# The attention's residual loaded by a transfer of its own, its bias added in eight pieces

## What was changed

The residual `r` is loaded from HBM by two transfers of its own, issued behind those of `xn`. GpSimd adds the bias to it in place, in eight pieces of 4 sequences: three ahead of the first power, two between the powers, three behind the first two fetches. The waits for `r_base` on ScalarE and on VectorE's normalisation go; the first addition of VectorE onto `r` waits for all eight instead.

```diff
+BASE_PIECES = 8
             for (lo, hi), name in zip(parts, ("h_in", "h_rest")):
                 sp.dma_start(xn[0:PATCHES, lo:hi, :], h_dram[lo:hi].rearrange("b n d -> n b d")).then_inc(q[name], 16)
                 sp.dma_start(xn[PATCHES:N, lo:hi, :], txt[lo:hi].rearrange("b n d -> n b d")).then_inc(q[name], 16)
+            sp.dma_start(r[0:PATCHES, :, :], h_dram.rearrange("b n d -> n b d")).then_inc(q["r_in"], 16)
+            sp.dma_start(r[PATCHES:N, :, :], txt.rearrange("b n d -> n b d")).then_inc(q["r_in"], 16)
...
             begin(0)
-            act.wait_ge(q["r_base"], 2)
             act.wait_ge(q["shift_ok"], 1)
...
+            PIECE = B // BASE_PIECES
+
+            def base(n):
+                at = r[:, PIECE * n:PIECE * n + PIECE, :]
+                nc.gpsimd.tensor_tensor(at, at, bias[:, :].unsqueeze(1).to_broadcast([N, PIECE, D]),
+                                        ALU.add).then_inc(q["r_base"], 1)
             pool.wait_ge(q["bias_w"], 1)
-            for (lo, hi), name in zip(parts, ("h_in", "h_rest")):
-                pool.wait_ge(q[name], 32)
-                nc.gpsimd.tensor_tensor(r[:, lo:hi, :], xn[:, lo:hi, :],
-                                        bias[:, :].unsqueeze(1).to_broadcast([N, hi - lo, D]),
-                                        ALU.add).then_inc(q["r_base"], 1)
-            rstds(pool, nc, rstd, half, q, parts)
+            pool.wait_ge(q["r_in"], 32)
+            for n in range(3):
+                base(n)
+            rstds(pool, nc, rstd, half, q, parts[:1])
+            for n in range(3, 5):
+                base(n)
+            rstds(pool, nc, rstd, half, q, parts[1:], done=1)
...
             pool.wait_ge(q["xn_ok"], 2)
             fetch(0, 0, True)
             fetch(1, 1, True)
+            for n in range(5, BASE_PIECES):
+                base(n)
...
             def add_cema(i, c, m, first):
                 dve.wait_ge(q["cema_done"], i + 1)
-                if not first:
+                if first:
+                    dve.wait_ge(q["r_base"], BASE_PIECES)
+                else:
                     dve.wait_ge(q["r_ok"], i)
...
             variances(dve, nc, xn, st, mean, gap, rstd, q, parts, ("h_in", "h_rest"))
-            dve.wait_ge(q["r_base"], 2)
             dve.wait_ge(q["rstd_ok"], 1)
```

More of the change, by code:

```diff
@@ L620, in attention @@
         W = ps_o[0:N, 0, 256:256 + D]
-        names = """setup_pool half_ok h_in h_rest bv_done bias_ok bias_w r_base st_ok
+        names = """setup_pool half_ok h_in h_rest r_in bv_done bias_ok bias_w r_base st_ok
             m_gap m_ok var_ok rstd_ok shift_ok xn_ok xn_rest hankel_in toeplitz_ok cema_done cema_added
@@ L1033, in variances, with rstds @@
         nc.vector.tensor_tensor(rstd[:, c], rstd[:, c], gap[:, c], ALU.add).then_inc(q["var_ok"], 1)
-def rstds(pool, nc, rstd, half, q, parts):
+def rstds(pool, nc, rstd, half, q, parts, done=0):
     pool.wait_ge(q["half_ok"], 1)
-    for n, (lo, hi) in enumerate(parts):
+    for n, (lo, hi) in enumerate(parts, done):
         pool.wait_ge(q["var_ok"], n + 1)
```

## What the kernel has to compute

```python
h = jnp.concatenate([h, txt], axis=1)
h = h + _L0_attn_ref(_layernorm(h, axis=-1), ...)
# _L0_attn_ref: out_attn = softmax(mask(q k)) v @ W_out + b_out; w[0] * out_attn + w[1] * x_cema
h = h + _L0_ffn_ref(_layernorm(h, axis=-1), ...)
```

## The kernel as it stood

| what | value |
| --- | --- |
| time, median of 3 runs | 739.57 us |
| time of the profiled execution | 738.39 us |
| span of the profiled execution | 736.6 us |
| attention's first instruction, from the span's start | 107.3 us |
| two bias adds of GpSimd, each 81 x 2048 values | 4.50 and 4.52 us |
| two powers of GpSimd, each 81 x 16 values | 2.92 and 2.95 us |
| GpSimd busy over the span | 392.2 us (53%) |
| VectorE busy over the span | 459.0 us (62%) |
| TensorE busy over the span | 438.9 us (60%) |

### Its profile

The page is one execution under the profiler, slowest core; times in us unless marked ns, Lnnn a source line. Parts: engine busy times, 40 slices in busy tenths (PEclk is TensorE's granted clock), DMA queues, the critical chain, the costliest instruction groups (busy, mean ns, idle before and its releaser), DMA issues. The chain is left out here.

```text
span 736.6 us, 16667 instructions
## 1 busy us (share of the span) xinstructions
PE 438.9 (60%) x3468; PEld 376.2 (51%) x3469; DVE 459.0 (62%) x1445; ACT 280.4 (38%) x792; POOL 392.2 (53%) x464
## 2 busy tenths in 40 slices
PE   0119940699999998243332222108999999999200
PEld 0019940487878887232222212107888888888200
DVE  2257846767666775898665565105777777767266
ACT  0012310355555553242222211005777777767100
POOL 2033516322333332427777777753777777767455
PEclk9999985599999999555555555557999999999755
DMA  8930017444444410961111111112333333322066
GB/s 157 180 84 9 19 37 201 132 138 137 133 129 132 123 36 1 154 96 31 34 33 32 34 34 32 34 27 68 88 85 97 95 90 89 94 58 52 21 170 170
DMA packets 89548, 61.96 MB, mean 84 GB/s; under 512 B 23507, under 2 KB 82732, under 8 KB 89517
## 3 DMA queue, kind: packets, MB, share of 16 engines
q1 hardware_dynamic: 71257, 46.05, 26.6%
q0 software_dynamic: 11008, 11.15, 5.5%
q10 hardware_dynamic: 7252, 4.39, 2.7%
HBM read 44.25 MB, written 21.37 MB: 89 GB/s over the span
## 5 line engine op out<-in xcount | busy, mean ns | idle before, releaser
L1667 POOL DMA_INDIRECT expert_results<-y_e,place_e x144 | 140.0, 972 | 55.6 <-issue 35.7
L1226 POOL DMA_INDIRECT expert_slots<-rows,slot x128 | 126.5, 988 | 54.2 <-issue 38.4
L1715 PE MATMUL ps_ey<-w_sb,hidT_e 128*128 x576 | 98.9, 295 | 6.8 <-issue 2.4
L779 POOL TENSOR_TENSOR prob<-prob,top 81x648 f32<-81x648 f32 x32 | 40.5, 1266 | 107.7 <-DVE top L942 107.7
L1705 PE MATMUL ps_eh<-xT_e,w_now 128*128 128x128 f32 x576 | 95.8, 290 | 0.7 <-ACT w_now L1739 0.7
L1715 PEld LDWEIGHTS ps_ey<-w_sb,hidT_e 128*128 128x128 f32 x576 | 76.9, 194 | 15.7 <-issue 12.4
L1705 PEld LDWEIGHTS ps_eh<-xT_e,w_now 128*128 128x128 f32 x576 | 77.9, 196 | 4.9 <-ACT w_now L1739 1.2
L1761 DVE TENSOR_SCALAR b_now<-b_T 128x2 f32 x144 | 32.6, 227 | 57.0 <-ACT b_T L1723 32.7
L1739 ACT COPY w_now<-w_sb 128x256 f32 x144 | 58.3, 405 | 14.7 <-PE ps_eh L1705 12.0
L1770 DVE TENSOR_SCALAR hidT_e<-ps_eh,b_now 128x128 f32<-128x128 f32 x144 | 50.5, 351 | 11.3 <-PE ps_eh L1705 6.6
L1734 ACT COPY xT_e<-ps_ex 128x128 f32<-128x128 f32 x144 | 38.2, 265 | 38.5 <-PE ps_ex L1699 33.4
(11 more groups left out here) (231 smaller groups left out, 987.7 us busy)
## 6 DMA issues: line engine op xcount, KB each, us to landing
x_e<-expert_slots SPq DMA_DIRECT2D x144, 65.0 KB
w_sb<-in_L_ffn_W_dram SPq DMA_DIRECT2D x8, 1024.0 KB, 8.1
expert_slots<-blank SPq DMA_DIRECT2D x1, 4225.0 KB, 25.9
image<-in_x_dram SPq DMA_DIRECT2D x5, 756.0 KB, 27.3
hankel<-impulse_response SPq DMA_DIRECT2D x8, 410.1 KB
parts<-expert_results SPq DMA_DIRECT2D x16, 162.0 KB
parts<-expert_results ACTq DMA_DIRECT2D x16, 162.0 KB
expert_results<-y_e,place_e POOLq DMA_INDIRECT x144
```

Of the source, the lines that this page charges most:

```text
L779: nc.gpsimd.tensor_tensor(prob[u][:, :, :], prob[u][:, :, :], top[u][:, :].unsqueeze(2).to_broadcast([N, HEADS, N]), ALU.subtract).then_in ...
L1226: nc.gpsimd.indirect_dma_start(out=slots_dram, out_offset=bass.IndirectOffsetOnAxis(ap=slot[u][:, k, b:b + 1], axis=0), in_=rows[u][:, b, ...
L1667: nc.gpsimd.indirect_dma_start(out=results_dram, out_offset=bass.IndirectOffsetOnAxis(ap=place[u][:, 0:1], axis=0), in_=y[u][:, :], in_off ...
L1715: mm = pe.matmul(ps_y[v][:, 0:D], hidT[v][:, half, :], w2[:, D * half:D * half + D], start=(half == 0), stop=(half == 1))
```

## A guess before measuring

The prediction took a serial chain as the bound: `xn` lands, statistics, two GpSimd powers, fetches and shift. Waiting for `r` moves the second power's end from 133.4 to 141.0 us; nothing later absorbs it: +7.6 us, 747.2 us, range 744 to 750.

## Timing with the edit

New time over old: 1.0184, so slower.

The changed kernel takes 753.21 us (median of 4 runs, 750.07 to 759.39), the kernel before 739.50 us beside it (4 runs, 736.48 to 743.89). The ratio is 1.0184, with a 95% interval of 1.0136 to 1.0231, so the change costs some 13.7 us. The runs of the changed kernel lie far apart for a difference of this size; the profiled one took 755.25 us (span 753.4), the profiled one of before 738.39 (span 736.6), so the two traces are 16.8 us apart, more than the medians.

The account below looks back on a forecast made before the run.

Parts of the forecast that it names:

- the main mechanism: GpSimd waits for `r` before everything, the powers too, so the fetches start later: 7.6 us.
- the powers: On GpSimd: the first (2.92 us) ends near 135.6 us, the second near 141.0, against 133.4 before.
- The landing of `r`: `r`, behind `xn` on the same queue, costs 7.6 to 10.0 us and lands at 127.7 to 130.1, say 129.
- the last three pieces: GpSimd's bias adds behind the first fetches fall into its wait for the first scores and cost nothing.
- the impulse response: ScalarE's copy of it moves to about 132.8 us and is still ahead of its first use.
- The three pieces: GpSimd's bias adds ahead of the first power, 1.13 us each with some 0.1 of gap, end near 132.7 us.
- The removed stall: VectorE's 81x16 operation of 4.49 us loses its stall; first variances ready about 4.3 us earlier, near 121 us.
- The prediction's rival: `r` loads beside `xn`, landing near 121 us; powers at about today's times or 1 us later; 739 us; no separate chance.

## Afterwards

### Why the prediction was wrong in size and right in direction

The forecast was 7.6 us slower, 747.2 us, with 744 to 750 as the range; measured were 13.7 us more and 753.2 us. The direction and the main mechanism held: the powers, and with them the first fetches, come later because GpSimd waits for `r`. (The powers are GpSimd's raising of the variances to -1/2 for the layer norm, in two halves; the first fetch copies the first sequence out for TensorE, the first keys are VectorE's, and the first sum is the first attention result added onto `r`.) Three terms of the sum did not. The landing of `r` was put 1.9 us too early, 1.8 us at the first fetch; the last three pieces were put at nothing and cost 2.9 us by the first keys; and the late clock, 3.1 us more by the first sum and most likely the larger part of 2.0 more by the last, was not in the sum at all. These figures compare the two profiled executions, whose spans are 16.8 us apart. The medians are 13.7 us apart, and the changed kernel's own runs lie up to 9.3 us apart, so how much of the median each of the later steps holds is less certain.

**The main cause: the powers wait for the residual's load.** The changed program puts GpSimd's wait for `r` ahead of both powers, which do not need `r`. GpSimd idles 22.18 us until `r` lands, though the first variances are ready at 120.2 us, and the first fetch comes 35.5 us after the attention's start in place of 26.1: 9.4 us. With the load cut to one sequence of 32 and all else kept, the fetch came at 25.5 us and the time fell from 753.21 to 743.46 us, 9.75 of the 13.7 us. So it is shown that the wait for this load is the main cost; a kernel with the whole load and the powers ahead of the wait was not run.

**The load's length was mis-sized.** The prediction put the landing at 129 us, between 127.7 and 130.1, which is 21.7 us after the attention's start, between 20.4 and 22.8; it was 23.6. The first half of `xn` landed 7.8 us after the start in both traces, and `r` 15.8 us behind it, which is 5.3 us for each 1,296 rows. The prediction had 5.0 us for the second half of `xn` and then 8.9 us for the 2,592 rows of `r`, a value between twice the 5.0 us and twice the 3.8 us that it read for the impulse response. That 3.8 us is the time from the landing of `xn` to that of the impulse response, and not the length of its transfer. The DMA view of the kernel before from 117 to 120 us, with `xn` still on its way, has 910 of 1,034 packets smaller than the 512 B of the rows of `xn`; a row of the impulse response has 324 B:

```profile
DMA packets 1034, 0.36 MB, mean 118 GB/s; under 512 B 910, under 2 KB 1034, under 8 KB 1034
```

With 5.0 us for each 1,296 rows, 1.1 of the missing 1.9 us are accounted for, and the last 0.8 us stays open. It may lie in the impulse response, which the prediction had land 3.8 us behind `r`. The DMA view of the changed kernel from 120 to 130.3 us reads:

```profile
DMA packets 3069, 1.37 MB, mean 133 GB/s; under 512 B 1063, under 2 KB 3068, under 8 KB 3068
```

1,063 of 3,069 packets are smaller than 512 B, nearly all of them rows of the impulse response, which was issued at 121.95 us behind `r`. So most of its transfer ran alongside the end of `r`, not behind it. That this made `r` late is not shown, as the second half of `xn` had the same company in the kernel before. The Trainium skill says of the order of transfers, in "DMA: Bandwidth & Descriptors", section "Queues, rings and completion order", that data descriptors carry no barrier and that completion isn't in order of issue for one issuing engine; the mixed packets here are in line with that. The impulse response itself was copied at 134.2 us (132.8 foreseen), in time for its first use at 156.9. The three pieces (3.69 us, 3.7 foreseen) and the powers (2.91) were right, so the landing accounts for the 1.8 us by which 9.4 exceeds 7.6.

**"The last three pieces cost nothing" failed.** The prediction put them at zero because GpSimd would otherwise wait for the first scores. GpSimd had that time, but the prediction did not ask what the pieces do to VectorE. Eight normalising operations of VectorE that took 2.16 us in the kernel before took 5.06 beside them, the longest single one 1.31 us where 0.33 is normal, about one piece of 1.25 us. The first keys stand behind them in VectorE's order: 2.9 us. Leaving the three pieces out restored 2.16 us with the whole load and with the cut one. The kernel before already showed the kind of stall, in the 4.49 us of an 81x16 addition beside GpSimd's big add, and the prediction counted its removal, but not its return with another operation. The Trainium skill, "SBUF — State Buffer", section "🔬 SBUF: two separate sides", calls it an exclusive lock that an operation of GpSimd or certain ones of VectorE hold for a whole instruction. The adds agree, 1.31 us being one piece and a bit. The powers do not: in the kernel before, eight normalising operations took 2.13 us while a power of 2.95 us ran beside them, so here the measurement decides, and that operation of GpSimd did not hold VectorE for its whole length.

**The clock wasn't in the sum.** The granted clock of TensorE has two levels here, 0.50 (1.2 GHz) and 1.00 (2.4 GHz). From the first keys to the first sum into `r` the kernel took 14.2 us before, with the upper level from 145 us, and 17.4 after, at the lower level throughout (it rose at 165.7 us), and the last sum came another 2.0 us later. It is a cost by itself: with three unread products in TensorE's gap and nothing else changed, the stretch took 13.7 us, and the median was 4.3 us lower, with runs that overlap those of the changed kernel. What makes the clock late is only partly settled. TensorE was idle for 3.6 us before its first scores, and filling that gap brought the clock forward by 15 us, with a relapse from 153.6 to 157 us; but leaving out only the last three pieces, which caused the gap, made TensorE as busy as in the kernel before (8.11 of 10 us, and then 9.00 of 9.00) and yet left the rise at 19.7 us after the first transposition, where the kernel before and the one with both the short load and no last pieces show 11. So part of when the clock rises depends on something these runs didn't isolate, and that the last pieces delay it is not shown for the whole load.

**The removed stall was worth little.** An 81x16 addition of VectorE took 4.49 us beside GpSimd's big add in the kernel before and 0.17 us after. The prediction expected the first variances 4.3 us earlier for it, and they were ready at 120.2 us against 125.2 (4.5 us earlier, counted from the attention's start). But with the load cut to one sequence and the last three pieces left out, the fetches are only 0.8 us ahead of the kernel before: the five pieces and two powers then stand in one row on GpSimd, which takes up the rest.

The prediction's rival, that `r` would load beside `xn` and land near 121 us, did not happen: the whole load landed at 130.4 us.

### What to carry to other kernels

A wait placed ahead of an instruction that doesn't need it delays that instruction all the same: here GpSimd stood idle for 22.18 us with a power's input ready. So work that depends on a late transfer is better placed behind the last step of the critical chain; that order was not run here. When work is moved into one engine's idle time, look at what the other engines execute in that time, and whether the trace already shows two of them slowing each other. A delay at the start of a dense TensorE stretch can cost more than its length, by the time at which the upper clock comes, as the 3.1 us behind the first keys show; read the granted clock in slices of one microsecond before and after.

### What the runs showed that was not expected

- The same stretch from the first keys to the first sum takes 17.36 us in three traces with a late clock (the changed kernel, the same with the load cut to one sequence, and the same without its last three pieces) and 14.2 us in two with an early one (the kernel before, and the changed kernel with both cuts). Within one kernel too the time goes with the mean granted clock: the four runs of the changed kernel took 750.07, 751.17, 755.25 and 759.39 us at 0.788, 0.787, 0.782 and 0.779. The kernel before varies in the same way, 735.44 us at 0.795 and 741.42 at 0.788.
- An operation of VectorE with one tensor in SBUF as source (`xn` normalised in place, 81x128) is held up by GpSimd's bias adds, up to 1.31 us for 0.33, but not by its powers of 81x16: in the kernel before, eight of them took 2.13 us from 130.30 us while the second power ran from 130.46 us.
